# Separate table tiles and earlier clears, a scan inside layer 3, and a redesigned node phase in a four-layer graph network

### What does this kernel compute?

```python
h = relu(layernorm(x))
x = x + L0(h)   # attention over source + destination features
x = x + L1(h)   # segment_sum by source of h[dst] @ W_lin + b + edge_attr_64 @ W_edge
x = x + L2(h)   # h + mlp(segment_sum((h[src] @ pw + pb) * filter(distance)))
x = x + L3(h)   # attention with edge_attr_16, gelu, layer norm
```

### What was edited?

The front's tables get one tile for each destination array, so that each partition's part of a store is one piece on both sides. ScalarE issues 38 of the 56 clears in the front's loop, three a group from the fourth to the thirteenth group, and 18 in layer 0's edge phase. The layer 2 bias `pb` is kept as three bf16 parts, as `fb2` was, and is added by TensorE. The fill phase is gone: layer 3's edge phase loads the logits, gathers the first row and scans in place, in a tile laid out by edge and head. The node phase behind layer 1 has three buffers of partial sums; its row sums and sums of squares are accumulated by ScalarE during activations, one per row of nodes; VectorE works on the sums of the next group before the features of the last; table copies and stores are ScalarE's.

```diff
@@ front
-        tab = [ph.sb(f"tab{q}", [P, GT, TW]) for q in range(3)]
+        tabs, tabd = ([ph.sb(f"{x}{q}", [P, GT, 132]) for q in range(3)] for x in ("tabs", "tabd"))
...
-                sp.dma_start(k.tab0s.rearrange("(p t) c -> p t c", t=NT)[:, group(g), :], tab[q][:, :, 0:132]).then_inc(tab_out[q], 16)
-                sp.dma_start(k.tab0d.rearrange("(p t) c -> p t c", t=NT)[:, group(g), :], tab[q][:, :, 132:264]).then_inc(tab_out[q], 16)
+                sp.dma_start(k.tab0s.rearrange("(p t) c -> p t c", t=NT)[:, group(g), :], tabs[q][:, :, :]).then_inc(tab_out[q], 16)
+                sp.dma_start(k.tab0d.rearrange("(p t) c -> p t c", t=NT)[:, group(g), :], tabd[q][:, :, :]).then_inc(tab_out[q], 16)
...
+            clears = [2 * g + max(0, min(g - 3, 10)) for g in range(NG + 1)]
             act.wait_ge(zeros_ready, 1)
             for g in range(NG):
-                k.clear(act, 2 * g)
+                k.clear(act, clears[g])
...
-                k.clear(act, 2 * g + 1)
+                for n in range(clears[g] + 1, clears[g + 1]):
+                    k.clear(act, n)
@@ node phase behind layer 1: sync engine
-                    if g >= 2:
-                        sp.wait_ge(rows_used, g - 1)
+                    if g >= 3:
+                        sp.wait_ge(rows_used, g - 2)
...
+            if post == 1:
+                for g in range(NG):
+                    load(g)
@@ VectorE
+                def total(g):
+                    xg, pt = k.X[:, group(g), :], part[g % 3]
+                    v.wait_ge(part_in[g % 3], (g // 3 + 1) * (16 * SUMS))
...
+                    v.scalar_tensor_tensor(out=xg, in0=y[:, :, :], scalar=0.0, in1=xg, op0=ALU.max, op1=ALU.add).then_inc(x_ready, 1)
+                def centre(g):
+                    xg = k.X[:, group(g), :]
+                    v.wait_ge(xsum_ready, g + 1)
+                    ch.link(v.tensor_scalar(m7[:, :], xsum[g % 2][:, :], 1.0 / D, None, ALU.mult))
+                    v.tensor_tensor(cen[:, :, :], xg, bc_last(m7[:, :], D), ALU.subtract).then_inc(cen_ready, 1)
+                def features(g):
...
+                    ch.link(v.reciprocal(r7[:, :], v7[:, :]))
...
+                    ch.link(v.tensor_tensor(xg, xg, h[q][:, :, :], ALU.add))
...
+                total(0)
+                for g in range(NG):
+                    if g + 1 < NG:
+                        total(g + 1)
+                    if g >= 1:
+                        features(g - 1)
+                    centre(g)
+                features(NG - 1)
-                v.tensor_tensor(tab[g % 2][:, :, :], psC[g % 2][:, 0:GT * D].rearrange("p (t c) -> p t c", c=D),
-                                bc_mid(k.pb[:, :], GT), ALU.add).then_inc(tab_ready, 1)
@@ ScalarE
+                def mean(g):
+                    act.wait_ge(x_ready, g + 1)
...
+                    for t in range(GT):
+                        last = act.activation(copied[:, t, :], k.X[:, g * GT + t, :], ACT.Copy, accum_out=xsum[g % 2][:, t:t + 1])
+                    last.then_inc(xsum_ready, 1)
+                def variance(g):
+                    act.wait_ge(cen_ready, g + 1)
+                    for t in range(GT):
+                        last = act.activation(sq[:, t, :], cen[:, t, :], ACT.Square, accum_out=xvar[:, t:t + 1])
...
+                    act.activation(v7[:, :], xvar[:, :], ACT.Sqrt, bias=eps[:, 0:1], scale=1.0 / D).then_inc(std_ready, 1)
+                def send(g):
+                    table(g)
+                    act.wait_ge(tab_ready, g + 1)
+                    act.dma_start(nodes(k.tab2)[:, group(g), :], tab[g % 2][:, :, :]).then_inc(tab_out[g % 2], 16)
+                mean(0)
+                for g in range(NG):
+                    if g + 1 < NG:
+                        mean(g + 1)
+                    variance(g)
+                    if g >= 2:
+                        send(g - 2)
+                    if g >= 1:
+                        transposed(g - 1)
+                send(NG - 2)
+                transposed(NG - 1)
+                send(NG - 1)
@@ TensorE
+                if pre == 2:
+                    pe.matmul(psC[g % NPC][:, 0:512], k.ones_bf[:, :], k.pb3[:, :], start=True, stop=False)
+                    pe.matmul(psC[g % NPC][:, 512:GT * P], k.ones_bf[:, :], k.pb3[:, 0:GT * P - 512], start=True, stop=False)
@@ edge phase of layer 3
+            if layer == 3:
+                sp.dma_start(AR[:, :, :], k.starts[0:k.EP, :].rearrange("(p s) c -> p s c", s=S)).then_inc(ar_in, 16)
...
+            if layer == 3:
+                pool.indirect_dma_start(first[:, :], None, k.ar_tab, bass.IndirectOffsetOnAxis(ap=k.first_dst[:, 0:1], axis=0)).then_inc(first_in, 16)
...
+                ch.link(v.tensor_copy(AR[:, 0, :], first[:, :]))
+                for h in range(HEADS):
+                    v.tensor_tensor_scan(out=AR[:, :, h], data0=k.keep[:, 0:S], data1=AR[:, :, h], initial=0.0,
+                                         op0=ALU.mult, op1=ALU.add).then_inc(ar_filled, 1)
...
-                    ch.link(v.tensor_tensor(sc[:, :, :], rq[:, :, 128:132].rearrange("p j h -> p h j"), k.AR[:, :, bass.ds(at, JC)], ALU.add))
+                    ch.link(v.tensor_tensor(sc[:, :, :], rq[:, :, 128:132].rearrange("p j h -> p h j"), AR[:, bass.ds(at, JC), :].rearrange("p j h -> p h j"), ALU.add))
@@ layer 0's edge phase
-                for n in range(2 * k.NG, 4 * k.NG):
+                for n in range(2 * k.NG + 10, 4 * k.NG):
                     k.clear(act, n)
@@ program
-        k.AR = sb("AR", [P, HEADS, k.S])
-        fill_phase(nc, k)
         edge_phase(nc, k, a, 3)
```

More of the change, by code:

```diff
@@ L124, in front_phase @@
     KB = BN // P
-    TW = 264
     pieces = [(0, 2), (2, 5), (5, 9), (9, NG)]
@@ L155, in front_phase @@
         src_hi, src_lo = ph.sb("src_hi", [P, S], BF), ph.sb("src_lo", [P, S], BF)
-        fb, fb_sum = ph.sb("fb", [3, 4 * D]), ph.sb("fb_sum", [3, 4 * D])
-        fb_part, pick = ph.sb("fb_part", [3, 4 * D], BF), ph.sb("pick", [P, 3])
+        fb, fb_sum = ph.sb("fb", [3, 2 * D]), ph.sb("fb_sum", [3, 2 * D])
+        fb_part, pick = ph.sb("fb_part", [3, 2 * D], BF), ph.sb("pick", [P, 3])
         psA, psC = ph.ps("psA", [P, 1024]), ph.ps("psC", [P, 2048])
@@ L194, in front_phase @@
             (k.fw2[:, :], a["L2_gnn_fw2"]),
-            (k.pw[:, :], a["L2_gnn_pw"]), (k.pb[:, :], a["L2_gnn_pb"].to_broadcast([P, D])),
+            (k.pw[:, :], a["L2_gnn_pw"]),
             (k.mw1[:, :], a["L2_gnn_mw1"]), (k.mb1[:, :], a["L2_gnn_mb1"].rearrange("o c -> c o")),
@@ L201, in front_phase @@
             (k.lnb[:, :], a["L3_gnn_ln_bias"].to_broadcast([P, D])),
-        ] + [(fb[:, j * D:(j + 1) * D], a["L2_gnn_fb2"].to_broadcast([3, D])) for j in range(4)]
+        ] + [(fb[:, j * D:(j + 1) * D], a[n].to_broadcast([3, D])) for j, n in enumerate(("L2_gnn_fb2", "L2_gnn_pb"))]
         def group(g):
@@ L386, in table @@
                 q = g % 2
-                tb = tab[g % 3]
+                ts, td = tabs[g % 3], tabd[g % 3]
                 pc = psC[:, 0:GT * 256].rearrange("p (t c) -> p t c", c=256)
@@ L392, in table @@
                     v.wait_ge(tab_out[g % 3], g // 3 * 32)
-                ch.step(v.tensor_tensor(tb[:, :, 0:D], pc[:, :, 0:D], bc_mid(k.b0[:, 0:D], GT), ALU.add))
-                ch.step(v.tensor_tensor(tb[:, :, 132:260], pc[:, :, D:2 * D], bc_mid(k.b0[:, D:2 * D], GT), ALU.add))
+                ch.step(v.tensor_tensor(ts[:, :, 0:D], pc[:, :, 0:D], bc_mid(k.b0[:, 0:D], GT), ALU.add))
+                ch.step(v.tensor_tensor(td[:, :, 0:D], pc[:, :, D:2 * D], bc_mid(k.b0[:, D:2 * D], GT), ALU.add))
                 v.wait_ge(self_ps, g + 1)
-                ch.step(v.tensor_tensor(tb[:, :, 128:132], sc[:, :, 0:4], bc_mid(bsc[:, 0:4], GT), ALU.add))
+                ch.step(v.tensor_tensor(ts[:, :, 128:132], sc[:, :, 0:4], bc_mid(bsc[:, 0:4], GT), ALU.add))
                 if g == 10:
@@ L400, in table @@
                 ch.step(v.tensor_tensor(k.sself[:, group(g), :], sc[:, :, 8:12], bc_mid(bsc[:, 8:12], GT), ALU.add))
-                v.tensor_tensor(tb[:, :, 260:264], sc[:, :, 4:8], bc_mid(bsc[:, 4:8], GT), ALU.add).then_inc(tab_ready, 1)
+                v.tensor_tensor(td[:, :, 128:132], sc[:, :, 4:8], bc_mid(bsc[:, 4:8], GT), ALU.add).then_inc(tab_ready, 1)
             def edges():
@@ L455, in prepare @@
                     ch.link(v.tensor_tensor(fb[:, :], fb[:, :], fb_part[:, :], ALU.subtract))
-                ch.step(v.tensor_copy(k.fb2[:, :], fb_sum[:, :]))
+                for n, parts in enumerate((k.fb2, k.pb3)):
+                    ch.step(v.tensor_copy(parts[:, :].rearrange("p (j c) -> p j c", c=D), bc_mid(fb_sum[:, n * D:(n + 1) * D], 4)))
             for g in range(NG):
@@ L619, in node_phase @@
         if post == 1:
-            part = [ph.sb(f"part{q}", [P, SUMS, GT, D]) for q in range(2)]
+            part = [ph.sb(f"part{q}", [P, SUMS, GT, D]) for q in range(3)]
             y2 = ph.sb("y2", N3)
```

(96 more changed lines are left out.)

### Where does the old version spend its time?

One profiled execution on the slowest core, in us unless ns is written; L12 is line 12 of the kernel. 1 busy time (PEld: TensorE's weight loads), 2 busy tenths in 40 slices (PEclk: granted clock), 3 DMA queues, 4 the chain that ended last, 5 costly groups with the idle time before them and its releaser, 6 DMA issues. The chain is left out here.

```text
span 10426.5 us, 101551 instructions
## 1 busy us (share of the span) xinstructions
PE 5664.4 (54%) x26343; PEld 4549.8 (44%) x26343; DVE 5866.3 (56%) x14797; ACT 2254.8 (22%) x4323; POOL 7598.0 (73%) x6982
## 2 busy tenths in 40 slices
PE   6056565564475555555551287878886433333330
PEld 5056565564364444444441244444444333333330
DVE  8078777777664444444441745555554355545556
ACT  2011111111343333333331133332323200000003
POOL 3477777776688888888888077777776677777775
PEclk7577777776555555555555555555556655555555
DMA  9755555554465555555553534333433244444442
GB/s 321 277 186 207 186 193 193 175 190 137 105 121 90 90 90 90 90 90 90 90 90 35 202 122 128 128 125 124 130 124 92 68 120 114 114 119 114 120 114 87
DMA packets 600390, 1376.12 MB, mean 132 GB/s; under 512 B 172453, under 2 KB 429322, under 8 KB 548850
## 3 DMA queue, kind: packets, MB, share of 16 engines
q0 software_dynamic: 400176, 461.91, 24.5%
q1 hardware_dynamic: 191850, 805.43, 21.7%
q10 hardware_dynamic: 8064, 105.98, 2.5%
HBM read 737.57 MB, written 635.23 MB: 132 GB/s over the span
## 5 line engine op out<-in xcount | busy, mean ns | idle before, releaser
L1172 POOL DMA_INDIRECT e_row<-tab,e_sidx x3136 | 2973.6, 948 | 1227.5 <-issue 955.1
L1559 POOL DMA_INDIRECT by_src<-e_sums,e_to x1568 | 2425.2, 1547 | 521.7 <-issue 386.2
L1172 POOL DMA_INDIRECT e_row<-tab0s,e_sidx x1568 | 1508.1, 962 | 486.4 <-issue 477.3
L1427 PE MATMUL e_scp<-wet,e_eft 16*128 16x4 f32 x3136 | 677.5, 349 | 1290.0 <-DMA e_eft<-in_edge_attr_T 1290.0
L1720 PE MATMUL e_sps<-e_f,e_same 128*128 128x128 f32 x3136 | 766.4, 426 | 1056.2 <-issue 1014.2
L1397 PE MATMUL e_eT<-ident,e_row 128*128 128x128 f32 x3136 | 710.4, 312 | 1026.4 <-DMA e_row<-tab0s,e_sidx 617.6
L1427 PEld LDWEIGHTS e_scp<-wet,e_eft 16*128 16x128 f32 x3136 | 672.8, 327 | 1294.9 <-issue 670.1
L1720 PEld LDWEIGHTS e_sps<-e_f,e_same 128*128 128x128 f32 x3136 | 703.8, 329 | 1097.1 <-issue 1039.8
L1217 DVE SCALAR_TENSOR_TENSOR e_row<-e_row,e_kb 128x132 f32<-128x132 f32 x3024 | 1084.7, 359 | 108.0 <-DVE e_row L1217 0.2
L999 DVE SCALAR_TENSOR_TENSOR e_f<-e_f,e_kb 128x132 f32<-128x132 f32 x3018 | 1078.5, 357 | 107.7
L1397 PEld LDWEIGHTS e_eT<-ident,e_row 128*128 128x128 f32 x3136 | 549.3, 219 | 1030.2 <-issue 932.9
(11 more groups left out here) (321 smaller groups left out, 7797.0 us busy)
## 6 DMA issues: line engine op xcount, KB each, us to landing
rows<-e_row SPq DMA_DIRECT2D x110, 1904.0 KB, 7.6
e_f<-spread SPq DMA_DIRECT2D x112, 1848.0 KB, 7.9
spread<-zero_rows ACTq DMA_DIRECT2D x56, 1848.0 KB
rows<-e_row SPq DMA_DIRECT2D x55, 1792.0 KB, 6.3
e_attr<-in_edge_attr_T SPq DMA_DIRECT2D x56, 896.0 KB, 11.3
e_row<-tab,e_sidx POOLq DMA_INDIRECT x3136, 2.6
by_src<-zero_rows SPq DMA_DIRECT2D x98, 480.0 KB
n_part<-by_src SPq DMA_DIRECT2D x98, 448.0 KB, 6.2
```

The costliest lines, as they stand in the source:

```text
L1172: pool.indirect_dma_start(R[q][:, j, 0:GC], None, table, bass.IndirectOffsetOnAxis(ap=sidx[q][:, j:j + 1], axis=0)).then_inc(tail_in[j // ...
L1427: mm = pe.matmul(scp[z][:, j * HEADS:(j + 1) * HEADS], eft[z][:, j * P:(j + 1) * P], k.wet[:, :], start=True, stop=True)
L1559: pool.indirect_dma_start(k.by_src[j % SUMS], bass.IndirectOffsetOnAxis(ap=to[q][:, j:j + 1], axis=0), sums[q][:, j, :], None, compute_op= ...
```

### What were the times without the change?

| | |
|---|---|
| median of three runs | 10427.06 us (10422.31 to 10431.58) |
| profiled execution, time / span | 10428.3 us / 10426.5 us |
| busy: POOL, DVE, PE, ACT | 73%, 56%, 54%, 22% of the span |
| mean granted TensorE clock | 0.573 |
| transfers | 1376.12 MB, 132 GB/s over the span |

### What happened to the run time?

New time over old: 0.9886, so faster.

| | before | after |
|---|---|---|
| median, four runs each | 10427.87 us | 10307.78 us (10301.55 to 10312.6) |
| ratio | | 0.9886, 95% interval 0.9875 to 0.9898 |
| profiled execution, time / span | 10428.3 / 10426.5 us | 10301.55 / 10299.7 us |
| mean granted TensorE clock | 0.573 | 0.572 |

A forecast was written before the change was run, and what follows sets the result against it. Full transfer engines and GpSimd's wait were to bound the front, the fill phase to delay layer 3's gathers, VectorE to bound layer 1's node phase. 10427 - 40 - 27 - 59, about 10301 us, range 10266 to 10345.

The forecast's parts named there:

- Node phase: Behind layer 1, VectorE bounds at 15.9 us a group; work and waits leaving it save some 65 us, net 59.
- the pipeline's ends: Node phase behind layer 1: fill and drain of the deeper pipeline give back 6 us.
- ScalarE's 14 passes: Node phase behind layer 1: 387 ns each, 5.4 us a group and about 2.5 more, fitting under VectorE's 11.3 us.
- the forecast's way to a slower kernel: Node phase: ScalarE's summing passes cost about 2.1 us each, a group takes 32 us, time 10585 us; slower: chance 0.02.
- Front: Front and start of layer 0: GpSimd waits for the spread table's last zero; larger pieces and moved clears save 40 us.
- larger pieces in the table stores: Front: own table tiles turn 528-byte pieces into 3,696-byte ones, freeing about 35 us of transfer time.
- the ten clears moved forward: Front: ten clears issued earlier fill gaps in the transfer engines, worth perhaps 5 us more.
- about 35 us of transfer time go: Front: the sync queue would need 71 us instead of 106 at the clears' rate.
- GpSimd's wait: Start of layer 0: the 69.7 us wait before the first scatter shrinks by 40 us, handed on whole by its gathers.
- Layer 3: Start of layer 3: without the fill phase, load and four scans hide behind the first 28 gathers, 27 us gone.

### Why the total was right and the front's split was wrong

**What made the kernel faster.** About half of the gain, 59 us of 120, is the node phase behind layer 1: with two reductions, a bias addition and the waits for ScalarE's squares off VectorE, which sets its pace, it took the kernel from 10423.1 to 10364.2 us by itself. The front's two changes together (table tiles of their own, ten clears issued earlier) give 32 us and layer 3's scans in its edge phase give 18 us, each measured alone.

**Node phase: right.** The forecast took two reductions, the bias addition and the wait for the squares off VectorE, 60 us over 14 groups, with small waits 65, and 6 back for the pipeline's ends. A group went from 15.9 to 11.0 us (11.3 forecast), and the stretch from first load to the next phase's first gather from 245.7 to 186.3 us, 59.4 us. The parts of the redesign were not run apart; in the trace, three VectorE instructions of 1.09 us and waits of 1.28 us are gone from a group, 4.5 of its 4.9 us. ScalarE's 14 passes were the danger; the forecast's way to a slower kernel priced one at 2.1 us, which nothing measured in the kernel before gave. With the accumulator they start 0.29 us apart, so they take about 4.1 us a group, where 5.4 us had been carried over from a pass of 387 ns that scales but does not sum; ScalarE stays well under VectorE's 11.0 us.

**Front: total nearly right, split wrong.** Forecast: 35 us from larger pieces in the table stores, 5 us from the ten clears moved forward, 40 together. Measured at GpSimd's first scatter: 34.9 us together. Split tiles alone gave 0 us (10423.5 against 10422.7 us), moved clears alone 20 us, and the tiles on top of them 14.5 us. The step that failed is the one from "about 35 us of transfer time go" to GpSimd's wait. Transfer time did go, 28 of the 35 us: the sync queue's share fell from 24.6% to 18.0% of 430 us with the tiles alone. But it went inside the front, where ScalarE issued two clears a group and almost nothing was left to move at its end (8 to 14 GB/s from 274 to 276 us in the kernel before, 0 to 11 GB/s from 270 to 274 us with the tiles alone). The other 28 clears belong to the next phase and started at 275.1 us with the tiles alone, against 276.7 us before. Only with more clears queued in the front is freed time used.

**The ten clears: mis-sized, 20 us for 5.** The forecast took the transfer engines for full and gave the ten clears only small gaps. Up to the scatter there were about 19 us of gaps, and moving the clears filled 10 of them. The other 10 us came from packets that took less time for the same bytes (the table stores 98.5 us instead of 105.6), for a reason that no run isolated. From 150 to 270 us the engines went from 327 to 385 GB/s while their busy share went from 0.97 to 1.03; that is mostly more clears and fewer stores in the stretch, as the clears move 401 GB/s for the time their packets take and the stores in small pieces 234.

**GpSimd's wait: right in size, but not all of it counts.** It shrank by 43.8 us (69.7 to 25.9), 40 forecast. But its gathers ahead of the wait began 9 us later (287.2 to 296.2), as the front's barrier came later: the next phase's first instructions run at 286 instead of 277 us, though VectorE's last instruction in the front ends within 1 us of where it did. Both before and after, the barrier follows the landing of the last table store. That store is issued at 267.4 us before and at 268.0 after, and took 8.0 us to land before and 16.4 us after, behind the longer queue of clears (3.4 us with the tiles alone). With the clears moved and the small pieces kept it was issued at 290 us only, and the delay of the gathers was 24 us.

**Layer 3: the phase right, the hiding not free.** The forecast gave 27 us, with load and scans hidden behind the first 28 gathers. From the stretch's first load to the first gather 27.5 us went, as said. The step that failed is that load and scans hide behind the gathers at no cost: the gathers were themselves held by the scans, which have two operands in SBUF. Four issues took 12.9 us instead of 3.8 with layer 3's part alone. That part gave 18 us; with the scans' flags read from PSUM it gave 29 us, and no issue was longer than 0.95 us under the scans. So of the 27 us, 9 us are lost behind the first gather by the traces, 11 us by the medians, to the two engines meeting.

**The sum: in part luck.** The time came out at 10308 us against 10301. Within the front the two wrong sizes nearly cancel, 14.5 us for 35 and 20 us for 5. The front as a whole fell short by 5 to 8 us and layer 3 by 9; these add up, and the parts measured alone make 109 us of the 126 that were forecast. That the whole gave 120 us is owed to 11 us that belong to no part of it: twelve microseconds of its trace lie in unchanged stretches.

### What carries over to other kernels?

Freed transfer time is worth something only if a queued transfer stands ready to use it at that moment: ask what is in the queue when the time comes free, and price the two changes as a pair. Before work is hidden behind another engine's issues, look in the trace for a place where the two already meet, and see whether the issue is longer there. A busy share near 1 says that engines are occupied, not with what; look at the GB/s of each queue for its own share, and at what would fill the gaps.

### What did the runs show of the hardware?

**A VectorE instruction with two SBUF operands holds GpSimd's indirect transfers.** With both operands in SBUF an issue under a 3.4 us scan took 3.01 to 3.90 us, with one of them in PSUM 0.94 us. The Trainium skill says it in "SBUF — State Buffer", section "SBUF: two separate sides": the port pair that VectorE and GpSimd share is locked for the whole instruction, also by a VectorE instruction with two SBUF inputs when GpSimd's reads SBUF. The two runs agree. The kernel before has both cases in its own trace. In the node phase behind layer 2 an issue falls on an addition of two SBUF tiles:

```profile
8175.08 1.09 DVE L785 TENSOR_TENSOR X<-n_y,X 128x896 f32<-128x896 f32 x1
8175.12 0.92 ACT L888 ACTIVATE n_hT<-n_psA 128x896 f32<-128x896 f32 x1 [2.44 <-PE n_psA L971]
8175.29 1.70 POOL L702 DMA_INDIRECT n_rg<-rows,end_row  x1 [0.30 <-issue]
```

The issue takes 1.70 us, and issues elsewhere take 0.94. It ends 0.8 us after the addition; the four that the scans held each end 0.75 us after a scan. In layers 0 and 3 VectorE multiplies for 3.9 us with the second operand in PSUM (`e_wx`):

```profile
722.36 3.89 DVE L1276 TENSOR_TENSOR e_row<-e_row,e_wx 128x3584 f32<-128x3584 f32 x1 [0.50 <-ACT e_rc L1351]
...
722.53 0.94 POOL L1172 DMA_INDIRECT e_row<-tab0s,e_sidx  x1 [0.30 <-issue]
```

Of 330 issues that start under such a multiplication none takes more than 0.96 us. The issue of 1.70 us would have given the price of the scans: an issue is held until the VectorE instruction ends, so four scans of 3.4 us leave room for four issues.

**A summing activation costs less than its two records.** A 128x128 activation with accumulator has 296 ns, the accumulator's read 187 ns, but passes start 0.29 us apart, so the read overlaps the passes:

```profile
5740.09 0.29 ACT L949 ACTIVATE n_copied<-X 128x128 f32<-128x128 f32 x1
5740.28 0.19 ACT L949 ACTIVATION_READ_ACCUMULATOR n_copied<-X 128x1 f32 x1
5740.38 0.29 ACT L949 ACTIVATE n_copied<-X 128x128 f32<-128x128 f32 x1
```

**The same busy share stands for different rates.** In 150 to 270 us the clears moved 401 GB/s for the time that their packets took, the table stores in 528-byte pieces 234 GB/s. With table tiles of their own the stores moved 9.96 MB in 22.2% of the same stretch, 374 GB/s.
